# Two short score blocks of a transposed attention pass put into one bank and one exponential, with their sums taken elsewhere

## The edit

Pass B gets seven steps instead of eight: the blocks of 256 and 128 columns (j = 6 and 7) are filled side by side into the odd bank, and one activation of 384 columns without a sum covers both. A new reduction on VectorE makes three sums of 128 columns each from the result; a new small GpSimd operation adds them (with a constant zero) into the two columns of the sums before the bias is made. Only units whose sums are used (heads 0 to 14) have it. The exponential four steps later waits for the reduction. The order of the block lengths becomes 1024, 384, 896, 384, 768, 512, 640 (before: 1024, 128, 896, 256, 768, 384, 640, 512), the scheduler gets the new stages and durations, and the eighth place of ScalarE's alternation holds an exponential of pass A alone.

```diff
-    B_ORDER = [0, 7, 1, 6, 2, 5, 3, 4]
+    B_STEPS = [(0,), (6, 7), (1,), (5,), (2,), (4,), (3,)]
+    NB = len(B_STEPS)
+    MERGED = 1
-    B_LONG = [(TB - j) * P for j in B_ORDER]
+    B_LONG = [sum(TB - j for j in js) * P for js in B_STEPS]
...
             if kind == "exp_b":
-                busy = cols_b(key[1]) * 0.8333e-3 + 0.143
+                busy = cols_b(key[1]) * 0.8333e-3 + (0.05 if key[1] == MERGED else 0.143)
+                return busy, busy + 0.1
+            if kind == "sum_b":
+                busy = B_LONG[MERGED] * 1.0417e-3 + 0.06
                 return busy, busy + 0.1
-        ATTENTION = dict(biased=(0.95, 1.0), ...
+        ATTENTION = dict(biased=(1.2, 1.25), ...
...
             def fill_b(u, p):
-                pe.wait_ge(s_exp_b, blocks_done(u, p - 2))
-                for c0 in range(base, end, WB)[::-1]:
-                    ...
-                engine.matmul(scores[:, base:base + P], mask[:, :], identb[:, :], start=False, stop=True,
-                              skip_group_check=True).then_inc(s_b_filled, 1)
+                pe.wait_ge(s_exp_b, steps_done(u, p - 2))
+                for j in B_STEPS[p]:
+                    base, end = at, at + (TB - j) * P
+                    for c0 in range(base, end, WB)[::-1]:
+                        ...
+                    made = engine.matmul(scores[:, base:base + P], mask[:, :], identb[:, :], start=False, stop=True,
+                                         skip_group_check=True)
+                    at = end
+                made.then_inc(s_b_filled, 1)
...
             def exp_b(u, p):
-                act.wait_ge(s_pv, k - NET + 1)
-                act.wait_ge(s_b_filled, k + 1)
-                engine.activation(att_t[:, ring:ring + end - base], scores[:, base:end], EXP, scale=SCALE,
-                                  accum_out=col_sum[:, n, j:j + 1]).then_inc(s_exp_b, 1)
+                if p == MERGED + NET:
+                    act.wait_ge(s_sum_b, biased_count(u))
+                act.wait_ge(s_pv, values_done(u, p - NET))
+                act.wait_ge(s_b_filled, steps_done(u, p))
+                if p == MERGED:
+                    engine.activation(att_t[:, ring:ring + end - base], scores[:, base:end], EXP, scale=SCALE).then_inc(s_exp_b, 1)
+                else:
+                    engine.activation(att_t[:, ring:ring + end - base], scores[:, base:end], EXP, scale=SCALE,
+                                      accum_out=col_sum[:, n, js[0]:js[0] + 1]).then_inc(s_exp_b, 1)
...
+            def sum_b(u):
+                ring = B_RING[MERGED]
+                dve.wait_ge(s_exp_b, steps_done(u, MERGED))
+                engine.tensor_reduce(three_sums[:, u % 2, 0:3], att_t[:, ring:ring + B_LONG[MERGED]].rearrange(
+                    "p (n c) -> p n c", c=P), AX.X, ALU.add).then_inc(s_sum_b, 1)
...
             def bias_of(x_):
-                pool.wait_ge(s_exp_b, blocks_done(w, TB - 1))
+                pool.wait_ge(s_exp_b, steps_done(w, NB - 1))
+                pool.wait_ge(s_sum_b, biased_count(w))
+                ev = small(engine.tensor_tensor(col_sum[:, w % 2, 6:8], three_sums[:, w % 2, 0::2], three_sums[:, w % 2, 1::2], ALU.add))
```

More of the change, by code:

```diff
@@ L131, in pieces_done, with steps_done, values_done @@
         return max(0, u * NP + c + 1)
+    def steps_done(u, p):
+        u, p = divmod(max(0, u * TB + p + 1), TB)
+        return u * NB + min(p, NB)
+    def values_done(u, p):
+        if u * TB + p < 0:
+            return 0
+        u, p = divmod(u * TB + p, TB)
+        return u * TB + sum(len(js) for js in B_STEPS[:p + 1])
     def blocks_done(u, i):
@@ L240, in load @@
             if last and q >= EARLY:
-                landed += (("fill_b", (UNITS - 1, TB - 1)),)
+                landed += (("fill_b", (UNITS - 1, NB - 1)),)
             return Stage("f_load", group * QUADS + q, after=landed)
@@ L389, in cols_b @@
         def cols_b(p):
-            return B_LONG[p]
+            return B_LONG[p] if p < NB else 0
         def work(kind, key):
@@ L397, in work @@
             if kind == "fill_b":
-                busy = cols_b(key[1]) * 0.42e-3 + 0.11
+                busy = cols_b(key[1]) * 0.42e-3 + 0.11 * len(B_STEPS[key[1]])
                 return busy, busy + 0.165
@@ L409, in work @@
             if kind == "exp_b":
-                busy = cols_b(key[1]) * 0.8333e-3 + 0.143
+                busy = cols_b(key[1]) * 0.8333e-3 + (0.05 if key[1] == MERGED else 0.143)
+                return busy, busy + 0.1
+            if kind == "sum_b":
+                busy = B_LONG[MERGED] * 1.0417e-3 + 0.06
                 return busy, busy + 0.1
             return ATTENTION[kind]
-        ATTENTION = dict(biased=(0.95, 1.0), log=(3.0, 3.05), parts=(0.8, 0.85), rows=(0.18, 0.25), rows_copy=(0.16, 0.22),
+        ATTENTION = dict(biased=(1.2, 1.25), log=(3.0, 3.05), parts=(0.8, 0.85), rows=(0.18, 0.25), rows_copy=(0.16, 0.22),
                          o_move=(0.34, 0.42))
@@ L424, in of_block, with step_at @@
             return divmod(k, TB)
+        def step_at(k):
+            u, p = divmod(k, TB)
+            return u, min(p, NB - 1)
         def pair_of(k):
@@ L431, in timetable @@
             for i in range(TB):
-                if 0 <= x_ - 2 < UNITS:
+                if 0 <= x_ - 2 < UNITS and i < NB:
                     main.append(("exp_b", (x_ - 2, i)))
@@ L444, in timetable @@
             "ACT": [main],
-            "PE": [[("fill_a", k) for k in pieces], [("fill_b", k) for k in blocks],
+            "PE": [[("fill_a", k) for k in pieces], [("fill_b", k) for k in blocks if k[1] < NB],
                    [("pv", (u, p)) for u, p in blocks if p % 2],
@@ L448, in timetable @@
             "DVE": [[("take", k) for k in pieces], [("rows_copy", x_) for x_ in range(1, UNITS + 1)],
-                    [("o_move", u) for u in range(UNITS)]],
+                    [("o_move", u) for u in range(UNITS)],
+                    [("sum_b", u) for u in range(UNITS) if goes_on(u)]],
             "POOL": [[(kind, x_) for x_ in range(1, UNITS + 1) for kind in ("log", "parts")],
@@ L472, in needs @@
                 if block(u, p) >= 2:
-                    yield "exp_b", of_block(block(u, p) - 2)
+                    yield "exp_b", step_at(block(u, p) - 2)
             elif kind == "pv":
                 u, p = key
-                yield "exp_b", key
+                yield "exp_b", step_at(block(*key))
                 if p == 1:
@@ L497, in needs @@
                     yield "pv", pair_of(block(*key) - NET)
+                    if key[1] == MERGED + NET and goes_on(key[0]):
+                        yield "sum_b", key[0]
             elif kind == "log":
@@ L506, in needs @@
                 yield "rows", key - 1
-                yield "exp_b", (key - 3, TB - 1)
+                yield "exp_b", (key - 3, NB - 1)
+                yield "sum_b", key - 3
+            elif kind == "sum_b":
+                yield "exp_b", (key, MERGED)
             elif kind == "rows":
@@ L530, in needs @@
                 if hh >= 2:
-                    yield "fill_b", ((hh - 2) * SLOTS + slot, TB - 1)
+                    yield "fill_b", ((hh - 2) * SLOTS + slot, NB - 1)
                 group, h = divmod(hh, NH)
@@ L557, in expected @@
                 t = expected("rows_copy", key - 1) + 0.8 + LEAD + LANDING
-            elif kind in ("take", "fill_a", "fill_b", "pv", "rows", "rows_copy", "o_move", "biased", "log", "parts"):
+            elif kind in ("take", "fill_a", "fill_b", "pv", "rows", "rows_copy", "o_move", "biased", "log", "parts", "sum_b"):
                 guessed[o] = engine_free["ACT"]
@@ L605, in due @@
                 t = start_of(("exp_b", of_block(k))) - HANDOVER if k < BLOCKS else start_of(main[-1]) + 10
+            elif kind == "sum_b":
+                t = start_of(("exp_b", (key, MERGED + NET))) - HANDOVER - work("sum_b", key)[1]
             elif kind == "o_move":
@@ L1023, in block_kernel @@
         col_sum = sb("col_sum", [P, 2, TB])
+        three_sums = sb("three_sums", [P, 2, 4])
         minus_half = sb("minus_half", [P, 4])
@@ L1172, in block_kernel @@
         s_exp_a, s_exp_b = signal("s_exp_a"), signal("s_exp_b")
+        s_sum_b = signal("s_sum_b")
         s_pv = signal("s_pv")
@@ L1210, in wait_bank @@
             elif kind == "attention":
-                pe.wait_ge(s_exp_b, BLOCKS)
+                pe.wait_ge(s_exp_b, UNITS * NB)
                 pe.wait_ge(s_max, UNITS * NP)
@@ L1250, in fill_b @@
                 qs, ks = q_stack[:, h % 2, slot, :], k_stack[:, h % 2, slot, :]
-                base, end = where(p)
-                j = B_ORDER[p]
+                at, _ = where(p)
                 if p == 0:
                     pe.wait_ge(s_shift[slot], 16 * (head(u) + 1))
-                pe.wait_ge(s_exp_b, blocks_done(u, p - 2))
-                for c0 in range(base, end, WB)[::-1]:
-                    c1 = min(end, c0 + WB)
-                    engine.matmul(scores[:, c0:c1], ks[0:ROWS_B, j * P:(j + 1) * P],
```

(44 more changed lines are left out.)

## What the kernel has to compute

```python
# x: (16, 1024, 256); 16 heads of 16; causal
cascade_bias = None
for i in range(H):
    att = jnp.einsum('btd,bsd->bts', q_rot, k_rot) * scale
    if cascade_bias is not None:
        att = att + cascade_w[i - 1] * cascade_bias
    att = jnp.where(causal, -jnp.inf, att)
    att = jax.nn.softmax(att, axis=-1)
    head_outputs.append(jnp.einsum('bts,bsd->btd', att, v[:, i]))
    cascade_bias = jnp.mean(att, axis=1, keepdims=True)
x = layernorm(x + concatenate(head_outputs) @ Wproj)
x = layernorm(x + moe_top1(x))      # 8 experts, 256 -> 128 -> 256
```

## Baseline

| what | us |
|---|---|
| median of 3 runs (3202.25 to 3204.49) | 3202.41 |
| profiled execution, its own time | 3202.95 |
| its span | 3201.1 |
| ScalarE busy | 2972.9 (93%) |
| TensorE busy (matmuls) | 2895.8 (90%) |
| VectorE busy | 2654.0 (83%) |
| GpSimd busy | 2049.8 (64%) |
| last exponential of pass B starts at | 3019.4 |

### Profiler output for the unedited kernel

How to read it: one execution, slowest core, us unless ns; L and a number is a source line. 1 busy time by engine, 2 the same in 40 slices (tenths; PEclk the granted TensorE clock), 3 DMA queues, 4 the chain that set the end, 5 groups by cost and what they waited for, 6 DMA issues and landing times. The chain is left out here.

```text
span 3201.1 us, 93665 instructions
## 1 busy us (share of the span) xinstructions
PE 2895.8 (90%) x29668; PEld 1647.3 (51%) x29668; DVE 2654.0 (83%) x9765; ACT 2972.9 (93%) x8562; POOL 2049.8 (64%) x5434
## 2 busy tenths in 40 slices
PE   6899999999989989999999999999999998999955
PEld 3344444444545545556555544655555544555544
DVE  8677777777788888898989888889899888999675
ACT  3899999999999999999999999999999999999744
POOL 5577777776654666776665566677665654666347
PEclk9899999999999999999999999999999999999978
DMA  5433434333344434444453433544543433445355
GB/s 164 127 100 94 133 95 126 94 111 105 102 122 136 118 101 136 140 131 130 127 145 101 140 100 104 155 140 131 155 122 108 132 99 88 132 134 149 99 193 172
DMA packets 273807, 399.34 MB, mean 125 GB/s; under 512 B 57509, under 2 KB 173229, under 8 KB 273312
## 3 DMA queue, kind: packets, MB, share of 16 engines
q1 hardware_dynamic: 258064, 354.96, 37.8%
q0 software_dynamic: 14976, 37.34, 4.0%
q10 hardware_dynamic: 272, 1.05, 0.1%
HBM read 289.38 MB, written 104.40 MB: 123 GB/s over the span
## 5 line engine op out<-in xcount | busy, mean ns | idle before, releaser
L1440 ACT ACTIVATE att_a<-att_a,neg_max 128x128 f32<-128x128 f32 (+7 forms) x2048 | 1736.9, 849 | 47.5 <-DVE neg_max L1559 45.9
L1450 ACT ACTIVATE att_t<-scores 128x1024 f32<-128x1024 f32 (+7 forms) x2048 | 1471.4, 719 | 23.9 <-PE scores L1260 21.7
L1258 PE MATMUL scores<-q_stack,k_stack 102*128 102x512 bf16 (+3 forms) x3072 | 845.2, 331 | 132.4 <-ACT att_t L1450 116.0
L1276 PE MATMUL pv<-att_t,v_sb 128*32 128x256 f32 (+7 forms) x16384 | 720.7, 294 | 8.2 <-DVE o_sb L1597 5.8
L1559 DVE CUSTOM_DVE_ANT_0 att_a<-side,window 128x512 f32<-128x512 f32 (+3 forms) x1064 | 615.6, 585 | 118.8 <-ACT att_a L1440 46.6
L1559 DVE CUSTOM_DVE_ANT_0 att_a<-scores,window 128x512 f32<-128x512 f32 (+3 forms) x984 | 568.8, 584 | 126.3 <-ACT att_a L1440 46.1
L1276 PEld LDWEIGHTS pv<-att_t,v_sb 128*32 128x32 f32 x16384 | 429.7, 109 | 339.4 <-issue 193.0
L1450 ACT ACTIVATION_READ_ACCUMULATOR att_t<-scores 128x1 f32 x2048 | 570.7, 279 | 0.0
L1440 ACT ACTIVATION_READ_ACCUMULATOR att_a<-att_a,neg_max 128x1 f32 x2048 | 560.9, 274 | 0.0
L1245 PE MATMUL side<-k_stack,q_stack 99*128 99x512 bf16 (+3 forms) x1552 | 492.2, 334 | 30.8 <-DVE neg_max L1559 12.0
L1258 PEld LDWEIGHTS scores<-q_stack,k_stack 102*128 102x128 bf16 x3072 | 249.5, 98 | 491.5 <-ACT att_t L1450 320.3
(11 more groups left out here) (345 smaller groups left out, 4728.3 us busy)
## 6 DMA issues: line engine op xcount, KB each, us to landing
runner_r<-in_experts SPq DMA_DIRECT2D x137, 384.0 KB, 3.5
of_proj<-in_xt SPq DMA_DIRECT2D x49, 1024.0 KB
qk_parts<-of_proj SPq DMA_DIRECT2D x128, 384.0 KB, 2.8
q_stack<-qk_parts SPq DMA_DIRECT2D x256, 96.0 KB
k_stack<-qk_parts SPq DMA_DIRECT2D x256, 96.0 KB
q_stack<-qk_parts SPq DMA_DIRECT2D x256, 64.0 KB
k_stack<-qk_parts SPq DMA_DIRECT2D x256, 64.0 KB
head_out<-o_sb SPq DMA_DIRECT2D x252, 64.0 KB
```

Source lines behind the costliest of these rows:

```text
L1258: engine.matmul(scores[:, c0:c1], ks[0:ROWS_B, j * P:(j + 1) * P], qs[0:ROWS_B, j * P + c0 - base:j * P + c1 - base], start=True, stop=True)
L1276: made = engine.matmul(pv[32 * c:32 * c + 32, 0:2 * P].rearrange("p (n r) -> p n r", r=STRIP)[:, j:TB, :], lhsT, w[:, 0:TB - j, c * STRIP: ...
L1440: engine.activation(taken, taken, EXP, scale=-1.0, bias=neg_max[:, n, i:i + 1], accum_out=row_sum[:, n, i:i + 1]).then_inc(s_exp_a, 1)
L1450: engine.activation(att_t[:, ring:ring + end - base], scores[:, base:end], EXP, scale=SCALE, accum_out=col_sum[:, n, j:j + 1]).then_inc(s_ ...
```

## Timing with the edit

The edit hardly moved the run time (-0.48%).

| | us |
|---|---|
| before, median of 6 runs | 3203.45 (3196.04 to 3207.61) |
| changed, median of 6 runs | 3187.93 (3182.22 to 3192.12) |
| ratio changed / before | 0.9952, 95% interval 0.9941 to 0.9963 |
| profiled execution of the changed kernel, its own time and its span | 3189.36, 3187.6 |

The kernel is faster, by 0.5% or 15.5 us. The forecast was 3162 us (3138 to 3205), 40 us faster: the direction is right, and the time lies inside the range, but the gain is well under half of the forecast one.

What follows compares the result with a forecast made beforehand. The prediction took ScalarE to set the pace through the whole attention, with VectorE and TensorE close behind. 3202 us less 60 saved on ScalarE plus 20 lost again gave 3162 us, range 3138 to 3205.

Steps and rivals of the forecast that it cites:

- The step that failed: Second half of the attention: fuller VectorE gives back 20 us of the saving, some 44 units per 500 us.
- The saving on ScalarE: Pass B: two short exponentials at 0.605 us become one at 0.37, saving 0.235 us a unit, 60 us over 256 units.
- The reduction's length: VectorE: a plain reduction of 384 columns put at 0.46 us, 240 of them adding about 110 us to its 2654.
- further waits for VectorE's takes: Later half: ScalarE, already waiting 40.2 us for VectorE's takes, would wait 10 to 15 us more.
- side work pushed behind the attention: After the attention: 5 to 10 us more of side work would be left to run there.
- a term that I had put at nothing: TensorE's fills of two blocks into one bank come in good time; its work stays, no added wait counted.
- VectorE's busy share: Later half: VectorE goes from about 90% busy to about 469 of 490 us, 96%.
- The way to a slower kernel in the forecast: Second half: VectorE and TensorE, at 97%, set the pace, costing over 60 us; about 3215 us; slower by over 0.2%: 0.13.

## Looking back

### Why the size was wrong and the direction right

In short: the saving came as forecast, and so did the direction. The step that failed is what the new reduction on VectorE would cost. It was put at 20 us and 45 were lost. "Attention" is here the stretch up to the start of the last exponential of pass B, "tail" what is behind it.

**The saving on ScalarE was right.** I had said that the two short exponentials cost 0.605 us a unit and a merged one without a sum 0.37, 60 us over 256 units. Summed over the trace of the changed kernel, pass B's exponentials take 60.7 us less (1294.4 to 1233.7). Apart the two short ones took 0.263 and 0.358 us, 0.621 together, and the merged one takes 0.381 us from start to next start. Both terms were a little low, their difference was right.

**The reduction's length was nearly right.** Put at 0.46 us, it measures 0.474 from start to next start, 114 us over 240 units; the record itself is 546 ns long, as its end overlaps the next start. The Trainium skill, "VectorE: DVE Perf Modes", section "The perf-mode tier table", lists this kind of reduction in the slowest mode only; at the 0.96 GHz that the page "Trainium Kernel Development and Optimization" of the Trainium skill gives for the engine (section "NeuronCore Architecture"), 384 columns at one a cycle come to an estimated 0.40 us before any fixed part, which the 0.474 us measured here agrees with.

**The step that failed is the price of that load.** I had allowed 10 to 15 us of further waits for VectorE's takes and 5 to 10 us of side work pushed behind the attention, 20 together. ScalarE's idle time inside the attention grew by 32.0 us and the tail by 13.7, 45.7 together. The main cause of the missing gain is the reduction on VectorE. With it left out and everything else of the change kept, the kernel took 3156.7 us, against 3187.9 with it and 3202.1 before. In the attention alone it costs 38.7 us (it ends at 2953.5 us without it, at 2992.2 with it), and ScalarE's idle time accounts for all of that (113.7 against 152.7 us).

The 32.0 us fall into three parts. The waits for VectorE's takes grew by 22.3 us (45.9 to 68.2). Of these 8.5 are one wait at the start, 11.1 us long where it had been 2.6; the other 13.8 are what I had allowed. The waits for TensorE's scores grew by 8.5 us (21.7 to 30.2), a term that I had put at nothing because the fills, TensorE's matmuls that make the scores, would come in good time. The rest, 1.2 us, is spread over other waits. Without the reduction the same two waits were 39.8 and 20.6 us, so both come with it; the waits for scores were 27 to 30 us in all four traces of seven steps with the full reduction. The longest wait for scores, 4.8 us, shows how TensorE can be late without being full: the fill stands in its order behind side work that waited for a transfer.

```profile
1071.74 2.07 PE L1372 MATMUL side<-w_proj,finisher_f 128*128 128x256 f32 x4 [1.98 <-DMA finisher_f<-head_out]
1073.74 1.10 PE L1411 MATMUL scores<-finisher_f,w_fold 128*32 128x128 f32 x16
1074.78 0.60 PE L1290 MATMUL scores<-q_stack,k_stack 102*128 102x512 bf16 x2
```

```profile
1075.56 1.02 ACT L1492 ACTIVATE att_t<-scores 128x1024 f32<-128x1024 f32 x1 [4.82 <-PE scores L1292]
```

**Why it was undersized.** I took VectorE's busy share as the measure, 90% going to 96%. It never got there: 457.7 of 500 us between 2000 and 2500 us, 92%. Its share does not price it either. The same reduction in the kernel before costs 8 us (3210.3 us, ratio 1.0024), with VectorE 1276.8 of 1400 us busy between 1500 and 2900 us; in the changed kernel it is 1283.2, nearly the same, and the reduction costs 31, of which some 9 belong to the start. The likely difference is how fast ScalarE asks for the next take. With a column sum put back on the merged exponential, so that ScalarE had 23 us more work, and the reduction kept, its waits for VectorE fell from 68.2 to 52.9 us and the time rose only by 3, to 3191.0 us. Some 5 us of that is the wait at the start, which is short in that kernel; behind it 12 of the 23 us show. So VectorE's operations were in part hidden under ScalarE's work as long as ScalarE had more of it, and the saving and the new load could not be priced one by one and added. The Trainium skill, "Perfetto Trace Analysis", section "Identifying the Most-Contended Engine", has one optimize the engine with the highest occupancy. ScalarE was that engine here, at 93% before the change, and the trace agrees as far as taking 60.7 us from it, with no reduction on VectorE, gave 45 us.

**The longer tail was foreseen, at about half its size.** The attention now ends 27 us sooner, while the expert tiles of the group before have fewer gaps to stand in. Five tiles are left over where none was before, and the tail is 13.7 us longer. The reduction is not needed for this: without it the attention is shorter still, seven tiles are left and the tail is 18.2 us longer than before. Nor is it the order at the end: with the last head's values multiplication moved up by 19 us the tail stayed at 193.2 us. What the attention wins is lost there to a quarter without the reduction (18.2 of 65.9 us) and to a half with it (13.7 of 27.2).

**TensorE's load was a false suspect.** The way to a slower kernel in the forecast had TensorE, at 97%, as a pacing engine beside VectorE. It was 95% busy (475.6 of 500 us). Leaving out two matmuls of 128 columns a unit took 22.6 us off it and left the kernel's time at 3186.2 us.

**What stays open.** The timetable is built anew for each kernel, so a new stage also moves others. The place at the start is one. ScalarE's wait of 11.1 us ends where the queue of transfers shows this; the store of zeros that the next head's scores wait for stands behind the rows of the bias:

```profile
111.06 0.73 SPq L2180 DMA_DIRECT2D k_stack<-rowsT  x1
111.84 0.45 SPq L2143 DMA_DIRECT2D k_stack<-in_zeros  x1
...
113.52 0.61 PE L1276 MATMUL scores<-k_stack,q_stack 99*128 99x512 bf16 x1 [6.17 <-DMA k_stack<-in_zeros]
...
115.20 0.40 ACT L1477 ACTIVATE att_a<-att_a,neg_max 128x128 f32<-128x128 f32 x1 [11.09 <-DVE neg_max L1601]
```

Before the change and without the reduction it stood ahead of them:

```profile
103.06 0.30 SPq L2089 DMA_DIRECT2D k_stack<-in_zeros  x1
```

```profile
103.37 0.30 SPq L2136 DMA_DIRECT2D k_stack<-in_zeros  x1
```

The third unit's first exponential of pass B starts at 119.57 us before, at 116.88 without the reduction and at 125.83 in the changed kernel, so the place is worth about 6 us against the kernel before and 9 of the 38.7 that the reduction costs the attention. It is an accident of this timetable: with a reduction of 128 columns, and with the sum put back on the merged exponential, the store stands early again (103.96 and 104.86 us). How much of the other 29.8 us is VectorE's time itself and how much is the rest of the rearranged order was not separated. With the reduction cut to 128 columns and 0.20 us, 10.5 of them came back for more than half of the length; that points to a part that does not go with the length, but one trace does not prove it. No run kept the old order with the reduction dropped into it, and none had the sum put back with the reduction left out.

### What to carry to other kernels

When work is moved from the pacing engine to its supplier, price it with the pacing engine already at its new speed: the same 0.47 us operation cost 8 us in all in the kernel with the slower ScalarE and 31 in the one with the faster, 9 of them by one ill-placed store. A share of busy time of the supplier does not show this; the row to read is the pacing engine's wait for it, and the cheapest test is the change without the moved work. Where a list scheduler builds the order, look at the longest wait of each run before comparing two runs: one place can be worth more than the effect that is looked for. Where side work fills the gaps of a main stage, a shorter main stage leaves some of it over, so count what stands behind the stage's end and expect part of the gain to go there.

### What the runs showed of the hardware

A sum on ScalarE's exponential costs 0.085 us (0.465 against 0.381 us from start to next start at 384 columns), though the read of the accumulator has a record of 0.2 to 0.3 us. Joining two exponentials saves the rest of the fixed part: 0.263 and 0.358 us apart, 0.465 together with a sum, so 0.156 us for one instruction less. All four are means over 256 units, in the traces of the kernels before and after. In a third trace, with the sum put back on the merged exponential, pass B's exponentials took 23.0 us more over 256 units, 0.090 us a sum.

VectorE's reduction from SBUF takes 0.20 us for 128 columns and 0.47 us for 384 (start to next start, means of those with no idle time behind them), so about 1.05 ns a column and a small fixed part.
